# A new order of opening and attention in a gated cross-attention kernel, with one conversion moved to a transfer

## The edit

- The second tile's statistics and mean move ahead of the first tile's last two maxima, its normalization ahead of most of the first tile's reciprocals, and it is done in two slices, so that the first chunk of scores waits for 128 columns only.
- GpSimd scales the skip weights and makes the second tile's rstd before any division; then it issues a converting transfer that writes the high part of A's group 1 straight from HBM, waits for the second tile's normalization, and divides.
- ScalarE makes V instead of VectorE, and the conversions of A's group 0 move behind the second tile's exponentials. The copies of turned probabilities are dealt out anew between VectorE and ScalarE. Sums of exponentials go to PSUM.
- Ten dummy matmuls are added around the first tile's skip product.
- The second tile's centering is done on VectorE in two pieces of 256 columns, instead of two of 128 there and one of 256 on ScalarE.
- The low parts of A come in half groups; VectorE makes the low parts of B's first half, GpSimd those of the second.

```diff
-    xf_parts = [[(0, 1), (2, 3)], [(0,), (1,), (2, 3)]]
-    ps_xt = [[bank[2], bank[4]], [bank[0], bank[1], bank[5]]]
+    xf_parts = [[(0, 1), (2, 3)], [(0, 1), (2, 3)]]
+    ps_xt = [[bank[2], bank[4]], [bank[0], bank[5]]]
...
         # gpsimd
             deviation_x(0)
+            scale_skip()
+            deviation_x(1)
+            pool.dma_start(a_hi[:, 1], a_d[1]).then_inc(a1_hi_in, 16)
+            pool.wait_ge(xn_made[1], 2)
             divide(0, 0)
-            scale_skip()
             divide(0, 1)
-            deviation_x(1)
             divide(0, 2)
             divide(0, 3)
-            low_a0(0)
             for q in range(CHUNKS - 1):
                 divide(1, q)
+            low_a0(0)
+            low_a0(1)
+            pool.wait_ge(xf_made[1], 2)
             pool.wait_ge(wr_hi_made, 1)
             nc.gpsimd.tensor_tensor(wr_hl[:, :, 1], wr_raw[:], wr_hl[:, :, 0].bitcast(F32), ALU.subtract).then_inc(wr_lo_made, 1)
-            low_a0(1)
-            low_a(1)
+            low_a(1, 0)
             deviation_x1(0)
             deviation_x1(1)
+            low_a(1, 1)
             for g in range(2, GROUPS):
-                low_a(g)
-            for j in range(KR_CHUNKS - 2):
+                for s in range(2):
+                    low_a(g, s)
+            for j in range(KR_CHUNKS // 2, KR_CHUNKS):
                 low_b(j)
...
         # scalar
             exps(0, 0)
-            exps(0, 1)
             act.wait_ge(vs_in, 16)
             nc.scalar.activation(tanh_g[:], g_both, ACT.Tanh).then_inc(tanh_made, 1)
+            exps(0, 1)
             exps(0, 2)
             exps(0, 3)
+            act.wait_ge(tanh_made, 1)
+            act.wait_ge(v_made, 1)
+            nc.scalar.activation(v[:].rearrange("p t c -> p (t c)"), ps_v[:, 0:TILES * P], ACT.Copy,
+                                 scale=tanh_g[:, 0:1]).then_inc(v_copied, 1)
+            for q in range(CHUNKS):
+                exps(1, q)
+            copy_pt(0, 1)
             high_a0(0)
             high_a0(1)
-            split_a(1)
-            for q in range(CHUNKS):
-                exps(1, q)
             act.wait_ge(wr_in, 16)
             nc.scalar.activation(wr_hl[:, :, 0], wr_raw[:], ACT.Copy).then_inc(wr_hi_made, 1)
-            copy_pt(1, 0)
             copy_pt(1, 1)
             copy_pt(1, 2)
             center(0, 0)
             center(0, 1)
             high_xft(0, 0)
-            center(1, 2)
             high_xft(0, 1)
             high_xft(1, 0)
             high_xft(1, 1)
-            high_xft(1, 2)
...
+            split_b(2)
+            split_b(3)
             copy_gates()
...
         # vector
             largest(0, 0)
             largest(0, 1)
+            statistics(1)
             largest(0, 2)
+            mean(1)
+            reciprocals(0, 0)
             largest(0, 3)
-            reciprocals(0, 0)
-            statistics(1)
+            normalize(1, slice(0, P))
+            normalize(1, slice(P, N))
             reciprocals(0, 1)
-            mean(1)
-            dve.wait_ge(v_made, 1)
-            dve.wait_ge(tanh_made, 1)
-            nc.vector.tensor_scalar(v[:].rearrange("p t c -> p (t c)"), ps_v[:, 0:TILES * P], tanh_g[:, 0:1], None, ALU.mult).then_inc(v_copied, 1)
             reciprocals(0, 2)
-            normalize(1)
             reciprocals(0, 3)
...
             copy_pt(0, 1, 1)
             reciprocals(1, 2)
-            copy_pt(0, 2, 3)
             reciprocals(1, 3)
             divide_last()
+            copy_pt(1, 0, 1)
             add_x_first()
...
-            low_b_last()
+            low_b(0)
+            low_b(1)
...
         # tensor
             value(0)
             value(1)
+            keep_busy(6, bank[7])
             skip(0, 0)
             skip(0, 1)
+            keep_busy(4, bank[3])
             for q in range(CHUNKS):
                 energies(1, q)
```

More of the change, by code:

```diff
@@ L93, in build_program @@
     prob = per_tile("prob", [P, CHUNKS, 2, M])
-    prob_sum = per_tile("prob_sum", [P, CHUNKS, 2])
     prob_rec = per_tile("prob_rec", [P, CHUNKS, 2])
@@ L175, in build_program @@
     a_lo_made = sem("a_lo_made")
-    last_b_lo_made = sem("last_b_lo_made")
+    first_b_lo_made = sem("first_b_lo_made")
     b_lo_made = sem("b_lo_made")
@@ L198, in build_program @@
     pt_copied = sems("pt_copied")
+    pt_copied_act = sems("pt_copied_act")
     squared = sems("squared")
@@ L206, in build_program @@
     a_hi_made = sem("a_hi_made")
+    a1_hi_in = sem("a1_hi_in")
     b_hi_made = sem("b_hi_made")
@@ L285, in divide, with low_a @@
                                         ALU.mult).then_inc(norm_made[t], 1)
-            def low_a(g):
-                pool.wait_ge(a_hi_made, g)
-                nc.gpsimd.tensor_tensor(a_lo[:, g], a_raw[:, g], a_hi[:, g].bitcast(F32), ALU.subtract).then_inc(a_lo_made, 1)
+            def low_a(g, s):
+                chunks = slice(s * HALVES, (s + 1) * HALVES)
+                if g == 1:
+                    pool.wait_ge(a_in[1], 16)
+                    pool.wait_ge(a1_hi_in, 16)
+                else:
+                    pool.wait_ge(a_hi_made, g - 1)
+                nc.gpsimd.tensor_tensor(a_lo[:, g, chunks], a_raw[:, g, chunks], a_hi[:, g, chunks].bitcast(F32), ALU.subtract).then_inc(a_lo_made, 1)
             def low_b(j):
-                pool.wait_ge(b_hi_made, j // 2 + 2)
+                pool.wait_ge(b_hi_made, j // 2 + 1)
                 nc.gpsimd.tensor_tensor(b_lo[:, j], b_raw[:, j], b_hi[:, j].bitcast(F32), ALU.subtract).then_inc(b_lo_made, 1)
@@ L348, in exps @@
                     w = nc.scalar.activation(prob[t][:, q, b, :], ps_e[t][q][:, b * M:(b + 1) * M], ACT.Exp,
-                                             bias=minus_max[t][:, q, b:b + 1], accum_out=prob_sum[t][:, q, b:b + 1])
+                                             bias=minus_max[t][:, q, b:b + 1], accum_out=ps_e[t][q][:, 2 * M + b:2 * M + b + 1])
                 w.then_inc(exp_made[t], 1)
@@ L355, in copy_pt @@
                 nc.scalar.activation(prob_t[t][:, first:last + 1].rearrange("p q b n -> p (q b n)"),
-                                     ps_pt[t][part][:, 0:(last - first + 1) * 2 * P], ACT.Copy).then_inc(pt_copied[t], 1)
+                                     ps_pt[t][part][:, 0:(last - first + 1) * 2 * P], ACT.Copy).then_inc(pt_copied_act[t], 1)
             def center(t, part):
                 cols = part_columns(t, part)
-                act.wait_ge(x1_made[t], 1 if t == 0 else 2)
+                act.wait_ge(x1_made[t], 1)
                 nc.scalar.activation(xf[t][:, cols], signed_x1[t][:, cols], ACT.Identity, bias=minus_x1_sum[t][:],
@@ L371, in square @@
                     act.wait_ge(xf_made[t], 2)
-                act.wait_ge(xf_by_act[t], 2 if t == 0 else 1)
+                else:
+                    act.wait_ge(xf_by_act[t], 2)
                 if t > 0:
@@ L428, in _ @@
             exp_scores(1)
-            split_b(3)
             split_b(0)
             split_b(1)
+            split_b(2)
+            split_b(3)
             copy_gates()
@@ L434, in _ @@
             high_hg(1)
-            split_b(2)
             high_hg(2)
@@ L473, in reciprocals @@
                 dve.wait_ge(exp_made[t], q + 1)
-                nc.vector.reciprocal(prob_rec[t][:, q, :], prob_sum[t][:, q, :]).then_inc(rec_made[t], 1)
+                nc.vector.reciprocal(prob_rec[t][:, q, :], ps_e[t][q][:, 2 * M:2 * M + 2]).then_inc(rec_made[t], 1)
             def copy_pt(t, first, last):
@@ L514, in scale_gates @@
             def scale_gates(t):
+                if t == 0:
+                    dve.wait_ge(tanh_made, 1)
                 dve.wait_ge(ln2_step[t], 2)
@@ L571, in low_hg, with low_b @@
                                         hgt_hi[:, own].rearrange("p j n -> p (j n)").bitcast(F32), ALU.subtract).then_inc(hgt_lo_made, 1)
[L573 to L576, removed]
+            def low_b(g):
+                own = slice(2 * g, 2 * g + 2)
+                dve.wait_ge(b_hi_made, g + 1)
+                nc.vector.tensor_tensor(b_lo[:, own], b_raw[:, own], b_hi[:, own].bitcast(F32), ALU.subtract).then_inc(first_b_lo_made, 1)
             def finish(t, n):
@@ L622, in _ @@
             low_xft(1, 1)
-            low_xft(1, 2)
             copy_score_t()
@@ L662, in energies @@
                 if q < 2:
-                    pe.wait_ge(xn_made[t], 2 if t == 0 and q > 0 else 1)
+                    pe.wait_ge(xn_made[t], q + 1)
                 if (t, q) == (0, 3):
@@ L667, in energies @@
                 if (t, q) in ((1, 2), (1, 3)):
-                    pe.wait_ge(exp_made[0], 1 if q == 2 else 3)
+                    pe.wait_ge(rec_made[0], 1 if q == 2 else 3)
                 nc.tensor.matmul(ps_e[t][q][:, 0:2 * M], xn[t][:, q * P:(q + 1) * P],
@@ L676, in skip @@
                 if (t, s) == (1, 0):
-                    pe.wait_ge(exp_made[1], 1)
+                    pe.wait_ge(rec_made[1], 1)
                 cols = slice(s * N // 2, (s + 1) * N // 2 + t * s)
```

(23 more changed lines are left out.)

## The program it belongs to

```python
def _L0_xattn_ref(pcd_up, pcd_down, Wq, Wk, Wv, Wskip):
    q = jnp.einsum('oc,bcn->bon', Wq, pcd_up)
    k = jnp.einsum('oc,bcm->bom', Wk, pcd_down)
    v = jnp.einsum('oc,bcm->bom', Wv, pcd_down)
    energy = jnp.einsum('bcn,bcm->bnm', q, k) / scale
    attention = jax.nn.softmax(energy, axis=-1)
    x = jnp.einsum('bnm,bcm->bcn', attention, v)
    skip = jnp.einsum('oc,bcn->bon', Wskip, pcd_up)
    return skip + x
...
    scores = xf @ Wr.T
    top_vals, top_idx = jax.lax.top_k(scores, TOPK)
    gates = jax.nn.softmax(top_vals, axis=-1)
    G = jnp.zeros((N, K), xf.dtype).at[jnp.arange(N)[:, None], top_idx].set(gates)
    h = jnp.einsum('nd,krd->nkr', xf, A)
    out = jnp.einsum('nkr,kdr->nd', h * G[:, :, None], B)
    return (out * SCALING).reshape(*prefix, -1)
x = x + jnp.tanh(g_xattn[0]) * _L0_xattn_ref(_layernorm(x, axis=-1), ctx_1024, ...)
x = x + jnp.tanh(g_ffn[0]) * _L0_ffn_ref(_layernorm(x, axis=-1), ...)
```

## The kernel as it stood

| | before |
|---|---|
| time, median of 3 runs | 54.56 us (54.44 to 55.18) |
| profiled execution, its own time | 54.59 us |
| its span on the slowest core (core 2) | 52.7 us |
| spans of the 8 cores | 50.3 to 52.7 us |
| busy: PE, PEld | 45.3 us (86%), 40.5 us (77%) |
| busy: DVE, ACT, POOL | 26.8 us (51%), 25.7 us (49%), 27.4 us (52%) |
| moved by DMA | 5.84 MB |

### Its profile

How to read it: one execution, slowest core, us unless ns; L and a number is a source line. 1 busy time by engine, 2 the same in 40 slices (tenths; PEclk the granted TensorE clock), 3 DMA queues, 4 the chain that set the end, 5 groups by cost and what they waited for, 6 DMA issues and landing times.

```text
span 52.7 us, 1184 instructions; the slowest of 8 cores (50.3 to 52.7 us)
## 1 busy us (share of the span) xinstructions
PE 45.3 (86%) x341; PEld 40.5 (77%) x341; DVE 26.8 (51%) x85; ACT 25.7 (49%) x72; POOL 27.4 (52%) x35
## 2 busy tenths in 40 slices
PE   1999899708599999994999999999999999999900
PEld 1999698504477845663799999999999999999800
DVE  0303545992435793679803899918998105012030
ACT  0192081999619954784999299525954000000000
POOL 3400040099690489994078999999999600000000
PEclk9999999999755999999999999999999999999999
DMA  0399679999999995100000000000000000410202
GB/s 0 80 293 143 126 196 289 376 331 324 299 324 330 339 324 196 37 3 0 0 0 0 0 12 0 6 0 0 0 0 0 0 0 12 145 54 27 72 0 100
DMA packets 3030, 5.84 MB, mean 111 GB/s; under 512 B 336, under 2 KB 1872, under 8 KB 3024
## 3 DMA queue, kind: packets, MB, share of 16 engines
q1 hardware_dynamic: 2592, 5.38, 33.6%
q10 hardware_dynamic: 432, 0.39, 2.4%
HBM read 5.24 MB, written 0.52 MB: 110 GB/s over the span
## 4 chain that ended last, share of the span: by engine, by line
PE 70%; DVE 9%; DMA 8%; issue 4%; POOL 2%; ACTq 1%; DVEq 0%; POOLq 0%
DMA ctx_sb<-ctx 8%; PE bank L670 8%; PE bank L769 8%; PE bank L779 7%; PE bank L649 7%; PE bank L647 7%; PE bank L648 7%; PE bank L774 7%; PE bank L707 4%; PE bank L695 4%; DVE minus_max L462 2%; PE bank L809 2%; DVE xf L505 2%; PE bank L739 2%; PE bank L680 2%
## 5 line engine op out<-in xcount | busy, mean ns | idle before, releaser
L647 PE MATMUL bank<-b_hi,hgt_hi 128*128 128x256 f32 x32 | 9.0, 281 | 0.0
L648 PE MATMUL bank<-b_lo,hgt_hi 128*128 128x256 f32 x32 | 9.0, 281 | 0.0
L649 PE MATMUL bank<-b_hi,hgt_lo 128*128 128x256 f32 x32 | 9.0, 281 | 0.0
L294 POOL TENSOR_TENSOR b_lo<-b_raw,b_hi 128x512 fp32r<-128x512 f32 x6 | 8.6, 1460 | 0.0
L284 POOL TENSOR_TENSOR prob_n<-prob,prob_rec 128x256 f32<-128x256 f32 x7 | 4.3, 614 | 6.2 <-DVE prob_rec L474 6.2
L290 POOL TENSOR_TENSOR a_lo<-a_raw,a_hi 128x1024 fp32r<-128x1024 f32 x3 | 7.1, 2386 | 0.0
L348 ACT ACTIVATE prob<-bank,minus_max 128x128 f32<-128x128 f32 x16 | 5.7, 370 | 2.8 <-DVE minus_max L462 2.8
L800 PE MATMUL bank<-const-bfloat16-1.0 128*128 128x128 bf16 x57 | 5.8, 279 | 1.1 <-PEq L32 1.1
L670 PE MATMUL bank<-g_bd,xn 128*128 128x256 f32 x16 | 5.6, 511 | 0.9 <-DVE xn L458 0.9
L800 PEld LDWEIGHTS bank<-const-bfloat16-1.0 128*128 128x128 bf16 x57 | 5.3, 132 | 1.2 <-issue 1.1
L648 PEld LDWEIGHTS bank<-b_lo,hgt_hi 128*128 128x128 f32 x32 | 6.0, 189 | 0.0
(11 more groups left out here) (89 smaller groups left out, 79.7 us busy)
## 6 DMA issues: line engine op xcount, KB each, us to landing
b_raw<-b SPq DMA_DIRECT2D x4, 512.0 KB, 12.4
a_raw<-a SPq DMA_DIRECT2D x3, 512.0 KB, 9.9
a_raw<-a SPq DMA_DIRECT2D x2, 256.0 KB, 7.4
out<-result SPq DMA_DIRECT2D x4, 128.0 KB, 1.7
x_sb<-x ACTq DMA_DIRECT2D x2, 128.0 KB, 4.4
x_sb<-x SPq DMA_DIRECT2D x2, 128.0 KB, 4.9
vs_sb<-vs SPq DMA_DIRECT2D x1, 129.0 KB, 6.4
qk_sb<-qk SPq DMA_DIRECT2D x1, 128.0 KB, 2.7
```

Source lines behind the costliest of these rows:

```text
L294: nc.gpsimd.tensor_tensor(b_lo[:, j], b_raw[:, j], b_hi[:, j].bitcast(F32), ALU.subtract).then_inc(b_lo_made, 1)
L647: nc.tensor.matmul(dst, hi_l, hi_r, start=start, stop=False)
L648: nc.tensor.matmul(dst, hi_l, lo_r, start=False, stop=False)
L649: return nc.tensor.matmul(dst, lo_l, hi_r, start=False, stop=stop)
```

## Timing with the edit

The kernel now needs 5.0% less time.

| | before | after |
|---|---|---|
| time, median | 54.62 us (54.44 to 55.18, 4 runs) | 52.45 us (51.92 to 53.89, 4 runs) |
| ratio after to before, 95% interval | | 0.950 (0.938 to 0.962) |
| profiled execution, its own time | 54.59 us | 52.84 us |
| its span on the slowest core | 52.7 us (core 2) | 50.9 us (core 7) |
| spans of the 8 cores | 50.3 to 52.7 us | 48.9 to 50.9 us |

The kernel is 5.0% faster.

The account below looks back on a forecast made before the run. The second tile's scores set the pace in opening and attention, the only part open to gain; scores earlier 1.7 + shorter scores 1.2 - moved conversions and wider centering 0.4 = 2.5 us, giving 52.1 us, range 51.0 to 53.8 us.

Parts of the forecast that it names:

- The scores earlier by 1.7 us: Opening: statistics after two maxima, near 9.4 us, bring the second tile's scores to about 12.1 us, 1.7 us earlier.
- The dummy matmuls fill TensorE's wait: Second tile's scores: dummies bring them near 2.0 us instead of 3.6, of which about 1.2 us passes on.
- Then the exponentials and the divisions limit: Attention: 16 exponentials of 0.37 us, their sums and seven GpSimd divisions of 0.61 us limit next, ending near 17 us.
- Minus 0.4 us for three conversions moved and wider centering pieces: ScalarE's conversions behind the exponentials and the second tile's wider centering pieces: together a cost of some 0.4 us.
- The change can act only ahead of the first hidden product: From 25.33 us waits are an unbroken run of TensorE, so only the opening and the attention can gain.
- The transfer pays nothing itself: The converting transfer takes a conversion off ScalarE where ScalarE had slack, so it gains nothing itself.
- The feared other side: Issuing the transfer holds GpSimd several us ahead of all divisions; attention ends 1.5 us later, 56 us; slower by over 2%: 0.07.

## Afterwards

### Why the time came out near the prediction

The prediction was 52.1 us (51.0 to 53.8); the measured median is 52.45 us, and 51.92 and 52.05 us in the executions where no core was held up by 1 us or more. The direction, the start of the second tile's scores and the size of the sum held. How the sum is made did not hold in several places, and that the sum came out is luck in part.

**Main cause.** The second tile's scores start 1.74 us earlier (4.31 instead of 6.05 us after the first tile's), TensorE limits the attention from there but for 0.3 us, and the same new order shortens TensorE's idle times ahead of it, so that its clock no longer falls. With VectorE's old order put back alone, these scores started 0.66 us later and the last product ended 0.66 us later. With dummy matmuls put alone into the kernel before, its clock stayed up on every core and it took 53.21 us instead of 54.39 us: the clock is 1.2 us of the 2.6 us, the rest of the change the other 1.4 us.

**The scores earlier by 1.7 us: right.** It was worked out from the statistics moved ahead of two maxima, the rstd and a first slice of the normalization, and measured as 1.74 us. It left out one condition: the first tile's skip product, which TensorE makes ahead of these scores, had to end earlier too. It starts 3.08 us after the first scores instead of 4.08 us, because GpSimd scales its weights ahead of the divisions, and it ends together with the normalization's first slice; at its old place the scores could not have started before some 5.2 us (an estimate, 4.08 us and 1.1 us of matmuls) instead of 4.32 us.

**"The dummy matmuls fill TensorE's wait": the wrong cause for the right effect.** The scores did go from 3.61 to 1.97 us, and 1.34 us of that came through at the end, where 1.2 us was said. But with the ten dummies taken out of the changed kernel they took 1.97 us too, on all eight cores, and the kernel 51.8 us. The order had cut the waits of 1.67 and 0.88 us to 0.67 us and next to nothing. And the prediction read one core: on five of the eight the scores took 1.97 us already in before. The 1.34 us count because the time is that of the slowest core, and in 6 of 7 runs of the kernel before on one chip that was a core whose clock had fallen.

**"Then the exponentials and the divisions limit": wrong but for 0.3 us.** TensorE limits; its pieces follow each other from the scores to the end of the attention. The divisions ran when the prediction said, from 4.8 to 9.2 us after the first scores, and held TensorE up twice: its first two groups of transposes of the probabilities start 0.22 us behind the division that they need, and take 0.60 and 0.58 us instead of 0.44 us. That is the 0.30 us by which the attention takes longer from its scores on; the sum gave it no term.

**Minus 0.4 us for three conversions moved and wider centering pieces: wrong sign.** The change moves two conversions behind the exponentials; the third is the one that the transfer replaces. The stretch from the end of the attention to the first hidden product became 0.62 us shorter. A piece of 256 columns took 350 ns, with GpSimd waiting for it; before, one of 128 columns took 1029 ns and ended 0.08 to 0.09 us behind a subtraction on GpSimd, on every core. No run took this part of the change back alone.

**"The change can act only ahead of the first hidden product": wrong.** VectorE got two low parts of B to make ahead of the gated products, where it had one, and they took 1.72 and 2.30 us: 1.08 us each of work, the rest a wait for the subtraction that GpSimd ran at the time. The one of before took 1.37 us, 0.29 us of it such a wait. TensorE waits 0.54 us ahead of its first output product on core 7, and the stretch up to it is 0.67 us longer. With one of the two moved behind the gated products, the output products started 0.75 us earlier and the end came 0.7 us earlier, on the four cores that kept full clock there.

**"The transfer pays nothing itself": right only in one sense.** With the transfer out and the conversion on ScalarE ahead of the second tile's exponentials, the kernel took 53.42 us instead of 51.8 us on the same chip, as ScalarE waited up to 1.8 us for the load of A's group 1. With the conversion behind the attention it took 51.5 and 51.7 us, on another chip. What pays is that nothing ahead of the exponentials waits for that load; the transfer is one way to it, and a later place in ScalarE's list another. The feared other side, GpSimd held for several us by issuing it, did not come: 0.79 us, inside a wait.

The sum as predicted was 1.7 + 1.2 - 0.4 = 2.5 us. As measured it is 1.74 - 0.30 + 0.62 - 0.67 - 0.05 = 1.3 us on every core, against the cores of before with an undisturbed clock, and 1.2 us from the clock: 2.5 us of the 2.6 us measured. Two errors of 1.0 us (+0.62 for -0.4) and of -0.97 us (-0.30 and -0.67, not foreseen) cancelled by luck.

### What to carry to other kernels

Look at the granted clock and the duration of the same group on all cores before you explain the slowest one: here a group took 1.97 us on five cores and 3.5 us on three, and the difference was the clock behind one stage's idle times on TensorE. When an engine's list is reordered, check what each wait in it now stands ahead of: a conversion that is free in time can carry a wait for a load in front of the critical work, and a place later in the list can clear it as well as another engine or queue. When work is shifted to an engine off the critical path, read which engine shares its operands' memory at that moment, and what comes next in its list.

### What the runs showed of the hardware that had not been expected

TensorE's clock fell on some cores and not on others behind the same idle times: in before the waits were 1.67 and 0.88 us on three cores where it fell and on three where it did not, and 29 of 56 core runs on one chip show a lowered mean clock. In the changed kernel without its dummies, with waits of 0.67 us and less, it fell on none of 32; in two other variants on that chip, the one without the transfer and the one with VectorE's old order, one core run of 32 each shows a mean clock of 0.968, in runs whose waits were not traced. Where it fell, the granted clock was 0.50, the lower level, from 15 to 17 us on core 2 of before, and 1.34 us of time were lost.

VectorE and GpSimd held each other up in subtractions that read the same kind of data. The two operations of VectorE that overlap GpSimd's, in the changed kernel on core 7 (ns minimum, median, maximum):

```profile
L591 DVE TENSOR_TENSOR b_lo<-b_raw,b_hi x2: 1715/2010/2304, 30.4 to 32.1; 128x1024 fp32r<-128x1024 f32 x2
```

```profile
L300 POOL TENSOR_TENSOR b_lo<-b_raw,b_hi x4: 1277/1288/2272, 33.3 to 38.0; 128x512 fp32r<-128x512 f32 x4
```

VectorE's second piece ends at 34.37 us, 1.08 us behind the end of the subtraction that GpSimd ran when it started (33.29 us). Its first ends 1.09 us behind the end of GpSimd's of that time, and in before, where this operation took 1373 ns, it ended at 34.18 us, 1.08 us behind GpSimd's at 33.10 us. On five cores of each of the two kernels the distance is 1.08 to 1.09 us. So 1.08 us is VectorE's own work and the rest a wait for GpSimd's end. The other way round, GpSimd's first piece, which starts while VectorE's second runs, takes 2272 ns and ends 1.15 us behind it; the others take about 1280. The Trainium skill, "SBUF — State Buffer", section "Who interferes with whom", says that an operation of VectorE with two inputs in SBUF contends with one of GpSimd that reads SBUF; these numbers agree.
